# In-degrees of a graph layer from one-hot products in the first stage, scattered rows of 512 floats, and table fills placed around the first node loads

### What is the reference?

```python
xn = layernorm(x)
# graph block
h    = xn * g + b                                   # batch norm folded in later
agg  = segment_sum(h[src], dst)                      # sum over incoming edges
deg  = segment_sum(ones(E), dst)                     # in-degree of each node
conv = relu((agg / maximum(deg, 1)) @ W_conv + b_conv)
attn = performer_attention(first 64 rows of xn) @ Wo
x    = x + batchnorm(conv + attn + xn)
# mixing block: linear attention over all nodes
q, k, v = split(xn @ w_qkv)
kv  = sum_n phi(k)^T v ; z = 1 / (phi(q) . sum_n phi(k))
x   = x + (phi(q) kv z) @ w_proj + b_proj
# feed-forward block: shared layer and two banks of 8 routed experts
x   = x + ffn(layernorm(x))
```

### Which lines change?

The tables' rows become 512 floats: counts are no longer scattered. In-degrees are made in the first stage. VectorE splits each destination into a tile number and a row number; GpSimd compares each with a row of numbers, one pair of instructions for each of 80 edge tiles (125x80 and 125x125, bf16), in five batches of 16 with two buffers; TensorE multiplies the pairs and adds them up in one bank, in its program order after the attention; a transpose and three VectorE instructions leave `deg_rec` and `deg_has`. Of the 16 fills of `agg[0]`, 11 stay in the first stage and 5 are issued behind the loads of the first two node groups; the 16 of `agg[1]` wait on ScalarE for these loads to land. Three weight loads of 1024 KB move from the first stage to the end of the second. `same` is made without the running count. The third stage loads no counts and works out no reciprocals.

```diff
-AGG_W = 520
 AGG_ROWS = 10240
 ZERO_DMAS = AGG_ROWS // (P * 5)
+ZERO_FIRST = 11
+ROUND = 12582912.0
...
-    agg = [nc.dram_tensor(f"agg{k}", [AGG_ROWS, AGG_W], F32, kind="Internal").ap() for k in range(2)]
+    agg = [nc.dram_tensor(f"agg{k}", [AGG_ROWS, D], F32, kind="Internal").ap() for k in range(2)]
...
+        deg_rec = sb(mid, "deg_rec", [P, NT])
+        deg_has = sb(mid, "deg_has", [P, NT])
...
+            room = [w[:, :, :].rearrange("p c n -> p (c n)").bitcast(BF16) for w in (w_proj, w_conv)]
+            in_tile = [w[:, 0:BATCH * NT].rearrange("p (t e) -> p t e", t=BATCH) for w in room]
+            in_row = [w[:, BATCH * NT:BATCH * (NT + R)].rearrange("p (t e) -> p t e", t=BATCH) for w in room]
...
-                    sp.dma_start(w_v[:, :, :], qkv[:, :, 2 * D:3 * D]).then_inc(s_wv, 16)
-                    sp.dma_start(w_proj[:, :, :], a["L0_mix_w_proj"].rearrange("(c p) n -> p c n", p=P)).then_inc(s_wv, 16)
-                    sp.dma_start(w_conv[:, :, :], a["L0_gnn_W_conv"].rearrange("(c p) n -> p c n", p=P)).then_inc(s_wv, 16)
 
                     sp.wait_ge(s_zero, 1)
                     agg_z = agg[0].rearrange("(p k r) w -> k p r w", p=P, r=5)
-                    for k in range(ZERO_DMAS):
-                        sp.dma_start(agg_z[k], zeros[:, :, :].broadcast_to([P, 5, AGG_W])).then_inc(s_zeroed[0], 16)
+                    for k in range(ZERO_FIRST):
+                        sp.dma_start(agg_z[k], zeros[:, :, :].broadcast_to([P, 5, D])).then_inc(s_zeroed[0], 16)
...
+                    pool.wait_ge(s_place, 1)
+                    for b in range(NT // BATCH):
+                        wait(pool, s_deg, b - 1)
+                        for n in range(BATCH):
+                            k = slice(b * BATCH + n, b * BATCH + n + 1)
+                            pool.tensor_scalar(in_tile[b % 2][0:R, n, :], tile_no[0:R, :], dst_tile[0:R, k], None, ALU.is_equal)
+                            i = pool.tensor_scalar(in_row[b % 2][0:R, n, :], row_no[0:R, :], dst_row[0:R, k], None, ALU.is_equal)
+                        i.then_inc(s_hot, 1)
...
+                        pe.wait_ge(s_hot, b + 1)
+                        for n in range(BATCH):
+                            m = pe.matmul(bank[5][0:NT, 0:R], in_tile[b % 2][0:R, n, :], in_row[b % 2][0:R, n, :],
+                                          start=(b + n == 0), stop=(b == NT // BATCH - 1 and n == BATCH - 1))
+                        m.then_inc(s_deg, 1)
+                    pe.wait_ge(s_deg_in, 1)
+                    pe.transpose(bank[6][0:R, 0:NT], deg_in[:, :], ident[0:NT, 0:NT]).then_inc(s_deg_t, 1)
...
+                    ch.link(dve.tensor_scalar(dst_tile[0:R, :], dst_f[0:R, :], 1.0 / R, -0.496, ALU.mult, ALU.add))
+                    ch.link(dve.tensor_scalar(dst_tile[0:R, :], dst_tile[0:R, :], ROUND, None, ALU.add))
+                    ch.link(dve.tensor_scalar(dst_tile[0:R, :], dst_tile[0:R, :], -ROUND, None, ALU.add))
+                    dve.scalar_tensor_tensor(dst_row[0:R, :], dst_tile[0:R, :], -float(R), dst_f[0:R, :], ALU.mult, ALU.add).then_inc(s_place, 1)
...
+                    dve.wait_ge(s_deg, NT // BATCH)
+                    dve.tensor_copy(deg_in[:, :], bank[5][0:NT, 0:R]).then_inc(s_deg_in, 1)
+                    dve.wait_ge(s_deg_t, 1)
+                    dve.tensor_scalar(deg_has[0:R, :], bank[6][0:R, 0:NT], 1.0, None, ALU.min)
+                    ch.link(dve.tensor_scalar(deg_rec[0:R, :], bank[6][0:R, 0:NT], 1.0, None, ALU.max))
+                    ch.link(dve.reciprocal(deg_rec[0:R, :], deg_rec[0:R, :]))
...
-            count = [sb(st, f"count{i}", [P, C]) for i in range(2)]
-            sums = sb(st, "sums", [P, C, AGG_W])
+            sums = sb(st, "sums", [P, C, D])
...
+                        if isinstance(s, int) and s == 1:
+                            agg_z = agg[0].rearrange("(p k r) w -> k p r w", p=P, r=5)
+                            for k in range(ZERO_FIRST, ZERO_DMAS):
+                                sp.dma_start(agg_z[k], zeros[:, :, :].broadcast_to([P, 5, D])).then_inc(s_zeroed[0], 16)
+                        if isinstance(s, int) and s == NG - 1:
+                            qkv = a["L0_mix_w_qkv"].rearrange("(c p) n -> p c n", p=P)
+                            sp.dma_start(w_v[:, :, :], qkv[:, :, 2 * D:3 * D]).then_inc(s_wv, 16)
+                            sp.dma_start(w_proj[:, :, :], a["L0_mix_w_proj"].rearrange("(c p) n -> p c n", p=P)).then_inc(s_wv, 16)
+                            sp.dma_start(w_conv[:, :, :], a["L0_gnn_W_conv"].rearrange("(c p) n -> p c n", p=P)).then_inc(s_wv, 16)
                     groups(sp, load)
 
                 @block.gpsimd
                 def _(pool):
-                    pool.memset(sums[:, :, D + 1:AGG_W], 0.0).then_inc(s_ch, 1)
...
-                        act.wait_ge(s_same, s * C + c + 1)
                         wait(act, s_scat[c % 2], 16 * (s * 2 + c // 2 - 1) if not isinstance(s, int) or s >= 1 else 0)
-                        act.activation(sums[0:R, c, D:D + 1], count[par][0:R, c:c + 1], ACT.Copy)
-                        act.activation(sums[0:R, c, 0:D], bank[5][0:R, :], ACT.Copy).then_inc(s_ec, 1)
+                        act.activation(sums[0:R, c, :], bank[5][0:R, :], ACT.Copy).then_inc(s_ec, 1)
...
+                    for k in range(2):
+                        act.wait_ge(s_x[k], 32)
                     for k in range(ZERO_DMAS):
+                        act.dma_start(agg_z[k], zeros[:, :, :].broadcast_to([P, 5, D])).then_inc(s_zeroed[1], 16)
-                        act.dma_start(agg_z[k], zeros[:, :, :].broadcast_to([P, 5, AGG_W])).then_inc(s_zeroed[1], 16)
-                    act.wait_ge(s_ch, 1)
...
-                        wait(dve, s_ec, (s - 2) * C + c + 1 if not isinstance(s, int) or s >= 2 else 0)
                         dst_c = dst_f[0:R, bass.ds(s * C + c, 1)]
                         dve.tensor_scalar(same[par][0:R, c, :], dst_rows[0:R, bass.ds(s * G + c * R, R)], dst_c, None,
-                                          ALU.is_equal, ALU.add, accum_out=count[par][0:R, c:c + 1]).then_inc(s_same, 1)
+                                          ALU.is_equal).then_inc(s_same, 1)
...
-                        dma_rows(sp, mean[par][0:R], agg_g[0][s], s_agg[par])
-                        dma_rows(sp, mean_b[par][0:R], agg_g[1][s][:, :, 0:D], s_agg[par])
-                        dma_rows(sp, count_b[par][0:R], agg_g[1][s][:, :, D:AGG_W], s_agg[par])
+                        dma_rows(sp, mean[par][0:R, :, 0:D], agg_g[0][s], s_agg[par])
+                        dma_rows(sp, mean_b[par][0:R], agg_g[1][s], s_agg[par])
...
-                        pool.wait_ge(s_agg[par], 96 * (half + 1))
+                        pool.wait_ge(s_agg[par], 64 * (half + 1))
                         for c in which:
-                            pool.tensor_tensor(mean[par][0:R, c, D:AGG_W], mean[par][0:R, c, D:AGG_W], count_b[par][0:R, c, :], ALU.add)
...
-                        ch.link(dve.tensor_scalar(deg[0:R, 0, :], mean[par][0:R, :, D], 1.0, None, ALU.max))
-                        ch.link(dve.reciprocal(deg[0:R, 1, :], deg[0:R, 0, :]))
+                        wait(dve, s_mt, (s - 1) * (KC + 1) if not isinstance(s, int) or s >= 2 else 0)
                         dve.memset(mean[par][0:R, :, D + 1:D + 2], 1.0)
-                        dve.tensor_scalar(mean[par][0:R, :, D:D + 1], mean[par][0:R, :, D:D + 1], 1.0, None, ALU.min)
+                        dve.tensor_copy(mean[par][0:R, :, D], deg_has[0:R, bass.ds(s * C, C)])
                         for c in range(C):
-                            i = dve.tensor_scalar(mean[par][0:R, c, 0:D], mean[par][0:R, c, 0:D], deg[0:R, 1, c:c + 1], None, ALU.mult)
+                            i = dve.tensor_scalar(mean[par][0:R, c, 0:D], mean[par][0:R, c, 0:D],
+                                                  deg_rec[0:R, bass.ds(s * C + c, 1)], None, ALU.mult)
```

More of the change, by code:

```diff
@@ L176, in gps_layer_kernel @@
         dst_rows = sb(first, "dst_rows", [P, E], I32)
-        zeros = sb(first, "zeros", [P, 1, AGG_W])
+        zeros = sb(first, "zeros", [P, 1, D])
         s_dst = sem("s_dst")
@@ L187, in gps_layer_kernel @@
             node_no = sb(st, "node_no", [P, 1])
+            tile_no = sb(st, "tile_no", [P, NT])
+            row_no = sb(st, "row_no", [P, R])
+            dst_tile = sb(st, "dst_tile", [P, NT])
+            dst_row = sb(st, "dst_row", [P, NT])
+            deg_in = idx_f[:, 0, :]
             before = sb(st, "before", [P, R], BF16)
@@ L229, in gps_layer_kernel @@
             s_dup = sem("s_dup")
+            s_place = sem("s_place")
+            s_hot = sem("s_hot")
+            s_deg = sem("s_deg")
+            s_deg_in = sem("s_deg_in")
+            s_deg_t = sem("s_deg_t")
             s_att_in = sem("s_att_in")
@@ L286, in _ @@
                     ch.link(pool.memset(block_mask[64:P, 64:P], 1.0))
+                    ch.link(pool.iota(tile_no[:, :], pattern=[[1, NT]], base=0, channel_multiplier=0,
```

(16 more changed lines are left out.)

### Where does the old version spend its time?

How to read it: one execution, slowest core, us unless ns; L and a number is a source line. 1 busy time by engine, 2 the same in 40 slices (tenths; PEclk the granted TensorE clock), 3 DMA queues, 4 the chain that set the end, 5 groups by cost and what they waited for, 6 DMA issues and landing times.

```text
span 3259.0 us, 37340 instructions
## 1 busy us (share of the span) xinstructions
PE 2822.3 (87%) x11661; PEld 1988.3 (61%) x11661; DVE 1994.3 (61%) x3497; ACT 1072.1 (33%) x1730; POOL 1374.9 (42%) x1145
## 2 busy tenths in 40 slices
PE   4289898988399994899899999999999899999998
PEld 3166676665266663566566666666666566666666
DVE  4378888787289986555556555555545555555542
ACT  1066666665122222222223222323322223322222
POOL 1079898888266765222232222232222132222131
PEclk7599999999699996899999999999999999999999
DMA  9844444443799982010001110001110001110100
GB/s 376 312 115 104 90 103 96 97 101 65 155 227 236 236 205 82 16 38 26 26 26 38 38 38 26 26 25 38 38 38 25 25 25 38 38 38 25 33 6 26
DMA packets 186681, 270.07 MB, mean 83 GB/s; under 512 B 64998, under 2 KB 65126, under 8 KB 186456
## 3 DMA queue, kind: packets, MB, share of 16 engines
q1 hardware_dynamic: 124632, 206.02, 22.5%
q0 software_dynamic: 51456, 41.69, 7.1%
q10 hardware_dynamic: 10496, 21.30, 1.8%
HBM read 164.35 MB, written 104.36 MB: 82 GB/s over the span
## 4 chain that ended last, share of the span: by engine, by line
PE 50%; DVE 7%; issue 3%; ACT 0%; DVEq 0%
PE bank L110 12%; PE bank L111 11%; PE bank L112 11%; PE bank L1566 9%; PE bank L1558 3%; PE bank L1550 2%; PE bank L1489 2%; DVE w_v L1813 1%; DVE gates L1773 1%; DVE z L1825 1%; DVE zn_lo L1728 1%; DVE rest L1778 1%; PE bank L1540 1%; DVE place L1769 1%; DVE parts L1777 0%
## 5 line engine op out<-in xcount | busy, mean ns | idle before, releaser
L1458 POOL TENSOR_TENSOR halves<-hid,halves 128x500 fp32r<-128x500 f32 x160 | 200.4, 1252 | 928.1 <-ACT halves L1676 928.1
L1820 DVE TENSOR_TENSOR hid<-hid,bank 128x500 f32<-128x500 f32 x160 | 108.0, 675 | 421.3 <-PE bank L1550 421.3
L110 PE MATMUL bank<-w_lo,halves 128*125 128x512 f32 (+1 forms) x720 | 344.7, 479 | 0.0
L1676 ACT ACTIVATE halves<-hid 128x500 fp32r<-128x500 f32 x160 | 99.3, 621 | 700.4 <-DVE hid L1820 700.4
L1566 PE MATMUL bank<-kvp,qz 128*125 128x512 f32 x640 | 298.6, 609 | 6.5 <-DVE qz L1790 4.2
L110 PE MATMUL bank<-x_lo,w_hi 128*128 128x500 f32 (+1 forms) x720 | 291.9, 405 | 1.9 <-DVE x_lo L1735 1.9
L111 PE MATMUL bank<-x_hi,w_lo 128*128 128x500 f32 (+1 forms) x720 | 288.5, 401 | 0.0
L112 PE MATMUL bank<-x_hi,w_hi 128*128 128x500 f32 (+1 forms) x720 | 287.7, 400 | 0.0
L111 PE MATMUL bank<-w_hi,halves 128*125 128x512 f32 (+1 forms) x720 | 283.5, 394 | 0.0
L112 PE MATMUL bank<-w_hi,halves 128*125 128x512 f32 (+1 forms) x720 | 283.4, 394 | 0.0
L1788 DVE RECIPROCAL rden<-bank 128x500 f32<-128x500 f32 x80 | 262.6, 3283 | 31.0 <-PE bank L1558 31.0
(11 more groups left out here) (334 smaller groups left out, 6930.6 us busy)
## 6 DMA issues: line engine op xcount, KB each, us to landing
agg<-zeros SPq DMA_DIRECT2D x16, 1300.0 KB, 16.3
agg<-zeros ACTq DMA_DIRECT2D x16, 1300.0 KB, 16.0
mean<-agg SPq DMA_DIRECT2D x20, 910.0 KB
xn<-in_x SPq DMA_DIRECT2D x20, 896.0 KB
u<-in_x SPq DMA_DIRECT2D x20, 896.0 KB
u_dram<-u SPq DMA_DIRECT2D x20, 896.0 KB
w_proj<-in_x SPq DMA_DIRECT2D x20, 896.0 KB
z<-u_dram SPq DMA_DIRECT2D x20, 896.0 KB
```

The source lines that it names most:

```text
L110: pe.matmul(out, weights[0], moving[1], start=first, stop=False)
L1458: pool.tensor_tensor(gated_lo[0:rows, n % 2, :], whole, gated_hi[0:rows, n % 2, :].bitcast(F32), ALU.subtract).then_inc(s_gl, 1)
L1820: dve.tensor_tensor(hid[:, n % 2, :], hid[:, n % 2, :], bank[6][:, 0:G], ALU.mult).then_inc(s_hm, 1)
```

### How fast was the old version?

| | before |
|---|---|
| median of 3 runs | 3264.13 us (3261.7 to 3266.51) |
| the profiled execution's own time | 3260.78 us |
| its span | 3259.0 us |
| PE busy | 2822.3 us (87%) |
| PEld busy | 1988.3 us (61%) |
| DVE busy | 1994.3 us (61%) |
| POOL busy | 1374.9 us (42%) |
| ACT busy | 1072.1 us (33%) |

### What happened to the run time?

The edit cost 3.4% of the run time.

The changed kernel takes 3375.45 us (3366.33 to 3377.51, four runs) against 3264.75 us for the kernel before in the same runs: a ratio of 1.0335, 95% interval 1.0314 to 1.0356, or 110.7 us more. The prediction was 3282 us and its range ended at 3325 us.

The account below looks back on a forecast made before the run. ScalarE was taken to pace the seam of the first two stages, GpSimd, with TensorE nearly as full, the second. Sum: 3264 + 56 - 30 - 8 = 3282 us, range 3235 to 3325 us.

Parts of the forecast that it names:

- the seam of the first two stages: Where ScalarE's fills and first square root set the pace: ScalarE free at about 217 us, not 160.91, 56 us later.
- Three late batches of one-hots: End of first stage: 96 GpSimd instructions after the attention at about 0.25 us, 24 us, plus 3 us for products, transpose, reciprocals.
- Early one-hots hold VectorE up: First stage: the two early batches may delay VectorE's small operations, which wait for GpSimd, by 5 us.
- Waiting for the nodes 8 us, five more fills 16 us: Start of second stage: ScalarE waits 8 us for nodes and shares bandwidth with five fills of 3.2 us each, 16 us.
- Fills and weights that leave the first stage buy nothing: First stage: moving these transfers out gains no time, since transfers do not end that stage.
- Shorter rows make the scatter cheaper: Second stage: scatter nears the gather's 1246 ns; 80 tiles give 30 to 60 us, TensorE lets about 30 through.
- Third stage 8 us shorter: Third stage: loses two small chained VectorE operations in each of 20 groups and the count loads, 8 us.
- The way to a faster kernel: One-hots at 0.15 us, scatter at gather's price, shorter VectorE waits: second stage gains 60 us, time 3238 us; faster 0.27.

### Why was the prediction wrong?

The direction was right and the size was not: 18 us slower was forecast, 111 us was measured. Of the three terms of the sum, the seam of the first two stages was put at 56 us more and became 72.6; the second stage was put at 30 us less and became 43 more, the largest miss; the third stage was put at 8 us less, and was. The main causes of the measured time are two, and they are shown. First, three of the five batches of one-hots run after the attention at 1.04 us a pair of instructions, so the first stage ends 54.2 us later (164.4 against 110.2 us); with four buffers in place of two, and one batch left behind the attention, it ended at 138.8 us. Second, the comparison that makes `same`, once it no longer sums its result, waits for GpSimd's elementwise runs: 1457 ns in the mean instead of 334, and the second stage 43 us longer. With the summing form put back alone the kernel took 3327.56 us, 71 us above the kernel before instead of 111, and its second stage was as long as before; with the plain form put alone into the kernel before, its way from the first square root to the third stage grew from 703.5 to 747.3 us. The fills around the node loads add a third piece of 18.4 us. With summing form, four buffers and the old place of the fills all put back, 26 of the 111 us were left.

Point by point:

- **Three late batches of one-hots, 24 us plus 3.** The place was right: two buffers, products behind the attention's last one in TensorE's order. The price was wrong. It was taken from another GpSimd instruction of the same shape (0.29 us) and rounded down to 0.25 us for each; the comparisons start 0.46 and 0.58 us apart, 1.04 us a pair, and the 48 late pairs took 50 us. This term was put at half of what it became.
- **Early one-hots hold VectorE up by 5 us.** They did not: the attention's last product came at 107.56 instead of 105.85 us, 1.7 us later. With four buffers, where two more batches ran beside VectorE's large operations, it was GpSimd that waited (2.61 us for an instruction of 0.47 us).
- **Waiting for the nodes 8 us, five more fills 16 us.** Right in kind, 24 us forecast and 18.4 us measured: ScalarE began to issue 11.2 us after the stage began and took 57.9 instead of 50.7 us. The two terms do not simply add up. From the first node load to the first square root the DMA engines moved 372 GB/s in the kernel before and 371 in the changed one; at that rate the five fills, 6.55 MB, take 17.7 us (an estimate), nearly all that was measured, and they began to move while ScalarE waited. With the old placement the square root came 49.6 instead of 69.1 us after the stage's first load; the wait and the five fills were not put back one at a time.
- **Fills and weights that leave the first stage buy nothing.** So it was for the fills: with all 16 back in the first stage it ended at 163.3 us, against 164.4 us in the changed kernel, where VectorE waits for the last one-hot product. The weight loads were not put back.
- **Shorter rows make the scatter cheaper, 30 us.** This step failed outright. The scatter took 2015 ns after 2004 ns, and the queue of GpSimd's gathers and scatters has 51456 packets in both kernels: the long rows had not been costing extra packets. That the gather of 512 floats takes 1246 ns tells nothing of rows; scatter and gather differ in more than row length. With the three costs undone (summing comparison, four buffers, fills placed as before), the stretch from the first square root to the third stage took 703.8 us against 703.5 before.
- **Nothing was said of the comparison.** The prediction read that a small VectorE operation can take 4269 ns beside GpSimd and applied it to the first stage alone. It did not ask which VectorE instructions the change gives a new form. The trace of before held the clue: from 320 to 800 us a plain `tensor_scalar` on 125x8 took 1231 ns in the mean, where the summing comparison on 125x125 took 334 ns in every instance. The Trainium skill, SBUF — State Buffer, section Who interferes with whom, says that `tensor_scalar`, "not the form that also writes out its accumulator", can take the ports that VectorE shares with GpSimd where its operands allow, and that whoever issues second blocks. On the form the trace agrees: the plain comparison took 3.64 us beside GpSimd's elementwise operations and 0.28 us where none was under way, the summing one 0.33 us beside one. The order it does not show: the blocked comparison's record starts 0.23 us before that of GpSimd's first operation.
- **Third stage 8 us shorter, for two small VectorE operations in each group and the count loads.** It was, by 7.7 us; no run separates the two.
- **The way to a faster kernel: one-hots at 0.15 us, a scatter at the gather's price, and shorter waits of VectorE.** None came: the comparisons started 0.52 us apart in the mean, the scatter stayed at 2.0 us, and VectorE waited longer.

Why an instruction that waits 1.1 us more costs 43 us in all: over the whole stage the 80 comparisons took 112.9 us instead of 26.7, 86 us more. VectorE's busy time grew by 55 us only (577.0 after 521.9 us): above all, no accumulator has to be read out (6.6 us less), and a 125x8 product that waits for GpSimd too, `st_tmp`, took 60.7 instead of 77.2 us. The stage grew by 43. Behind the comparison stands the sum that makes `ph`, behind it ScalarE's high half, behind that GpSimd's low half, and GpSimd is, with TensorE, the engine with the fewest gaps (427 and 431 of the 480 us from 320 to 800 us busy before, 401 and 418 after). The waits of the changed kernel, 320 to 800 us (us in total, times, longest):

```profile
ACT ph_hi L760 <- DVE ph L836: 67.9, 56, 3.1
...
POOL ph_lo L670 <- ACT ph_hi L760: 31.6, 22, 1.4
```

In the kernel before these were 16.3 and 0.3 us. The engine that blocks VectorE ends up waiting for it. TensorE's 2400 products of the stage also took 601 instead of 582 us, at a granted clock of 0.91 instead of 0.93, and 579 us at 0.93 with the summing form put back; how much of the 43 us that is was not separated.

The last stage was 6.4 us longer in the changed kernel's profiled execution, and 2.8 to 9.6 us longer in those of the experiments; what moves it is open. The change touches it only by keeping two constants in another buffer, and the kernel before with the plain comparison, which leaves them where they were, is the one with 9.6 us.

### What carries over to other kernels?

When a change takes work out of an instruction, ask what form is left: a VectorE comparison that only compares may wait for GpSimd where the one that also sums did not, so read the nearest plain form on SBUF operands in the same stretch before calling the change free. Work moved to an idle engine is free only until its buffers are full; count what is left behind the last consumer that can free them, and price it with a row of the same operation, not of the same shape. A price difference between two kinds of transfer is no evidence on row length: look whether the packet count would change.

### What did the runs show of the hardware?

- GpSimd's `tensor_scalar` with a per-partition scalar and bf16 output, one after the other, starts every 0.46 us at 80 elements and every 0.58 us at 125, while its 125x125 select at 7.57 us of the kernel before takes 0.29 us.
- Blocking goes both ways. A VectorE comparison of 0.28 us took 3.64 us beside GpSimd's elementwise run, and a GpSimd comparison of 0.47 us took 2.61 us beside a VectorE operation of 2.38 us. Section Who interferes with whom of the Trainium skill's SBUF — State Buffer puts it as "Issue order, not op shape, decides who blocks". Both directions stand in the traces here, but not who issued first: in both cases the blocked instruction's record starts earlier, by 0.23 and 0.11 us.
- A queue that issues 16 transfers of 1280 KB keeps its engine for 49.65 us beside the first node loads and for 57.91 us where five more fills from another queue are partly still under way. The issuing engine does no other work in that time, so the place of these issues in its program matters too.
- An adding scatter of 125 rows takes 2.0 us of GpSimd for rows of 520 floats and of 512 alike.
